# First layer's edge attention: three passes over all edges become one chunked stage

**Profiler page.** How to read it: one execution, slowest core, us unless ns; L and a number is a source line. 1 busy time by engine, 2 the same in 40 slices (tenths; PEclk the granted TensorE clock), 3 DMA queues, 4 the chain that set the end, 5 groups by cost and what they waited for, 6 DMA issues and landing times. The chain is left out here.

```text
span 3494.0 us, 61295 instructions
## 1 busy us (share of the span) xinstructions
PE 2215.2 (63%) x18013; PEld 1959.9 (56%) x18014; DVE 2100.4 (60%) x5067; ACT 359.1 (10%) x901; POOL 1662.1 (48%) x1676
## 2 busy tenths in 40 slices
PE   4399999985999844183686432615554833665664
PEld 2299999974999733173575322514542423554542
DVE  4588888887333373074587740624568824677876
ACT  0111111111000011000000010000002711111101
POOL 0177777730000003777775027777750067777710
PEclk9699999985555565555555555757667955777887
DMA  1266666641222304264563023625542654665640
GB/s 32 84 189 187 184 185 186 186 119 47 76 78 75 92 1 131 58 188 115 163 178 112 33 66 88 167 71 151 153 108 78 261 160 140 191 181 175 181 139 19
DMA packets 268485, 439.16 MB, mean 126 GB/s; under 512 B 50324, under 2 KB 156546, under 8 KB 264610
## 3 DMA queue, kind: packets, MB, share of 16 engines
q1 hardware_dynamic: 201762, 271.75, 24.7%
q0 software_dynamic: 66560, 165.39, 18.6%
HBM read 329.19 MB, written 107.76 MB: 125 GB/s over the span
## 5 line engine op out<-in xcount | busy, mean ns | idle before, releaser
L985 POOL DMA_INDIRECT rows<-gat_table,idx_src x832 | 815.3, 980 | 514.1 <-POOLq L1677 261.1
L695 POOL DMA_INDIRECT rows<-rel_src_table,idx x416 | 435.4, 1047 | 299.3 <-DVE idx L1314 153.9
L935 DVE TENSOR_TENSOR acc<-acc,psum 128x136 f32 (+1 forms) x1248 | 369.9, 296 | 171.7 <-DVE acc L935 43.3
L913 PE MATMUL psum<-rows,wide_a 128*128 128x136 f32 x1664 | 367.0, 388 | 50.6 <-issue 26.2
L913 PEld LDWEIGHTS psum<-rows,wide_a 128*128 128x128 f32 x1664 | 318.5, 277 | 62.3 <-issue 35.7
L671 PE MATMUL psum<-weighted,onehot 128*128 128x128 f32 x832 | 322.1, 491 | 0.2 <-DVE weighted L633 0.2
L1137 POOL DMA_INDIRECT x_nodes<-typed_table,idx_typed x212 | 203.8, 961 | 214.9 <-DMA h_t_spill<-h_t 150.6
L1092 PE MATMUL psum<-dst_parts,onehot_t 128*128 x2496 | 252.8, 178 | 38.2 <-DVE onehot_t L707 19.7
L808 PE MATMUL psum<-ident,h_nodes 128*104 128x128 f32 (+3 forms) x80 | 20.4, 424 | 404.2 <-DVE h_nodes L1066 387.7
L571 DVE TENSOR_TENSOR onehot<-iota,dst_local 128x512 bf16<-128x512 f32 (+1 forms) x209 | 143.8, 688 | 210.6 <-PE psum L673 210.2
L1092 PEld LDWEIGHTS psum<-dst_parts,onehot_t 128*128 128x128 bf16 x2496 | 212.8, 105 | 92.0 <-issue 45.0
(11 more groups left out here) (377 smaller groups left out, 4213.7 us busy)
## 6 DMA issues: line engine op xcount, KB each, us to landing
wide_a<-hot_rows SPq DMA_DIRECT2D x208, 256.0 KB
stash<-values SPq DMA_DIRECT2D x104, 256.0 KB
values<-stash SPq DMA_DIRECT2D x104, 256.0 KB, 2.7
hot_rows<-wide_a SPq DMA_DIRECT2D x104, 256.0 KB
onehot_t<-hot_t_rows SPq DMA_DIRECT2D x208, 128.0 KB
typed_table<-ring SPq DMA_DIRECT2D x25, 1024.0 KB, 3.9
edge_row<-dst_rows SPq DMA_DIRECT2D x106, 128.0 KB
edge_row<-relation_rows SPq DMA_DIRECT2D x106, 128.0 KB
```

The source lines that it names most:

```text
L695: nc.gpsimd.indirect_dma_start(out=rows[:, g, u, :], out_offset=None, in_=table[:, :], in_offset=bass.IndirectOffsetOnAxis(ap=idx[:, g * G ...
L913: last = nc.tensor.matmul(f.stages[n % len(f.stages)][:, (u % 2) * f.width:(u % 2 + 1) * f.width], f.onehot[:, q % HOT_RING, u, :], f.valu ...
L935: nc.vector.tensor_tensor(c.acc[:, windows[u], :], c.acc[:, windows[u], :], f.stages[n % len(f.stages)][:, (u % 2) * f.width:(u % 2 + 1) * ...
L985: nc.gpsimd.indirect_dma_start(out=rows[:, q % GAT_RING, u, 0:GAT_ROW], out_offset=None, in_=table[:, :], in_offset=bass.IndirectOffsetOnA ...
```

**Old kernel.**

| what | us |
|---|---|
| median of 3 runs (range) | 3498.59 (3497.7 to 3500.18) |
| the profiled execution, its own time / its span | 3495.78 / 3494.0 |
| scoring pass: first and last relation matmul (L1392) start at | 171.4 and 757.7 |
| softmax pass: between that and the first summing matmul at | 842.7 |
| summing pass: last matmul (L671) starts at | 1197.2 |

**Reference program.**

```python
pre_edge = hP1[dst] + hP2[src] + zP3[edge_type]
attn_e = leaky(pre_edge) @ y_w                       # 8 heads
m = jnp.maximum(attn_s, segment_max(attn_e, dst, num_segments=n))
e_e = jnp.exp(attn_e - m[dst])
denom = segment_sum(e_e, dst, num_segments=n) + e_s
t_e = hWc[src] + zWc[edge_type]
agg_e = segment_sum((e_e / denom[dst])[:, :, None] * t_e.reshape(-1, H, HD), dst, num_segments=n)
z_bar = segment_sum(z[edge_type], dst, num_segments=n) / jnp.maximum(deg, 1.0)[:, None]
```

**Patch.** The three passes become one stage, `attention_relational`, over the same five chunks. In turn k each engine goes through `relational_order(k)`: for seven turns a scoring group (ROWS) of chunk k alternates with one of seven steps of the softmax of chunk k-1, and the remaining scoring groups are then interleaved with the summing groups (SUMS) of chunk k-1. The logits are kept in two chunk buffers. The relation term of the scores is added by matmuls 512 columns wide, one set for each group. The relation counts move from the scoring to the summing group, and values, shares and counts of a step (344 columns) go through three rotating PSUM banks into one accumulator by one VectorE addition for each step. The one-hots for the sums are built in bfloat16, step by step, and ScalarE copies those of the values to float32. The head weights are applied to a group right after its value matmuls, no longer one group later. GpSimd, ScalarE and the loads are unrolled, and the node state is spilled to device memory and restored, because its space holds the scratch buffers.

```diff
-def edge_softmax(nc, c, heads):
...
-def pass_b(nc, c, heads):
...
-def attention(nc, c, heads, pass_a):
...
-def pass_a_relational(nc, c, table, z_parts, dst_parts, y_w, rel_count):
...
+ROWS, SUMS, SOFTMAX = range(3)
+SOFTMAX_STEPS = 7
+
+
+def relational_order(k):
+
+
+    ahead = list(range(chunk_groups(k)[0], sum(chunk_groups(k)))) if k < N_CHUNKS else []
+    behind = list(range(chunk_groups(k - 1)[0], sum(chunk_groups(k - 1)))) if k else []
+    turns = []
+    for step in range(SOFTMAX_STEPS if k else 0):
+        if ahead:
+            turns.append((ROWS, ahead.pop(0)))
+        turns.append((SOFTMAX, step))
+    marks = [((i + 0.5) / len(ahead), ROWS, q) for i, q in enumerate(ahead)]
+    marks += [((i + 0.5) / len(behind), SUMS, q) for i, q in enumerate(behind)]
+    return turns + [(kind, q) for _at, kind, q in sorted(marks)]
+
+
...
+    f.stored = [sem(f"stored{r}") for r in range(REL_ROWS)]
+    f.values_in = [sem(f"values_in{r}") for r in range(REL_LOADS)]
+    f.spilled, f.restored = sem("spilled"), sem("restored")
+    f.hots_ready, f.pre_ready = sem("hots_ready"), sem("pre_ready")
...
+def relational_softmax_vector(nc, c, f, dve, chain, k, step):
+
+    s0, n = CHUNKS[k]
+    logits = f.logits[k % 2]
+    if step == 0:
+        dve.wait_ge(f.logits_out, sum(chunk_groups(k)))
+        nc.vector.tensor_tensor(logits[:, :, 0:n], logits[:, :, 0:n],
+                                c.outside[:, s0:s0 + n].unsqueeze(1).to_broadcast([P, H8, n]), ALU.add).then_inc(f.masked, 1)
+    elif step in (1, 2):
+        half = step - 1
+        dve.wait_ge(f.turned, 2 * k + half + 1)
+        for h in half_heads(half):
+            last = nc.vector.tensor_tensor_scan(f.run[0:n, h, :], c.border[0:n, k, 0:P],
+                                                f.wide[0:n, (h % H4) * P:(h % H4 + 1) * P], -BIG, ALU.add, ALU.max)
+        last.then_inc(f.scanned, 1)
+        dve.wait_ge(f.scanned, 2 * k + half + 1)
+        for h in half_heads(half):
+            last = nc.vector.tensor_tensor_scan(f.seg_max[0:n, h, ::-1], c.border[0:n, k, 1:P + 1][:, ::-1],
+                                                f.run[0:n, h, ::-1], -BIG, ALU.add, ALU.max)
+        if half:
+            chain(last)
+            nc.vector.tensor_copy(f.edge_vals[0:n, 0], f.seg_max[0:n, :, 0])
+            nc.vector.tensor_copy(f.edge_vals[0:n, 1], f.seg_max[0:n, :, P - 1]).then_inc(f.edges_out, 1)
...
+    elif step == 4:
+        dve.wait_ge(f.carries_turned, k + 1)
+        chain(nc.vector.tensor_copy(f.carry_t[0:n].rearrange("p b h -> p (b h)"), f.small[0:n, 2 * P:2 * P + 2 * H8]))
+        for h in range(H8):
+            last = nc.vector.scalar_tensor_tensor(f.seg_max[0:n, h, :], c.not_first[0:n, k, :], f.carry_t[0:n, 0, h:h + 1],
+                                                  f.seg_max[0:n, h, :], ALU.add, ALU.max)
+        chain(last)
+        for h in range(H8):
+            last = nc.vector.scalar_tensor_tensor(f.seg_max[0:n, h, :], c.not_last[0:n, k, :], f.carry_t[0:n, 1, h:h + 1],
+                                                  f.seg_max[0:n, h, :], ALU.add, ALU.max)
+        last.then_inc(f.maxima, 1)
+    else:
...
+            def hots(q):
+                if q < groups_all:
+                    r = q % REL_HOTS
+                    dve.wait_ge(f.row_in[r], 32 * (q // REL_HOTS + 1))
+                    if q >= REL_HOTS:
+                        dve.wait_ge(f.rel_values, q - REL_HOTS + 1)
+                    for half in range(2):
+                        compare_row(nc, c, f.rel_hot_t[:, r, half], f.edge_row[0:HALF_RELS, r, 1], half)
+                    compare_row(nc, c, f.onehot_t[:, r], f.edge_row[:, r, 0]).then_inc(f.hots_ready, 1)
+
+            def prepare(q, k):
+                r, at = q % REL_HOTS, q * GROUP - CHUNK_AT[k]
+                if q >= REL_HOTS:
+                    dve.wait_ge(f.staged, GROUP * (q - REL_HOTS + 1))
+                for u in range(GROUP):
+                    s = q * GROUP + u
+                    last = nc.vector.tensor_scalar(f.onehot_b[:, r, u, :], c.iota_b[:, 0:P], c.dst_local[:, s:s + 1], None,
+                                                   ALU.is_equal)
+                last.then_inc(f.onehot_ready, 1)
+                for u in range(GROUP):
+                    s = q * GROUP + u
+                    nc.vector.tensor_scalar(f.rel_hot[:, r, u, :], c.iota_b[:], c.relation[:, s:s + 1], None, ALU.is_equal)
+                dve.wait_ge(f.values_in[q % REL_LOADS], 16 * (q // REL_LOADS + 1))
+                dve.wait_ge(f.exps_ready, 2 * k + 2)
+                rows = f.loaded[:, q % REL_LOADS, :, 0:D].rearrange("p u (h k) -> p u h k", h=H8)
+                nc.vector.tensor_tensor(rows, rows, f.shares[:, at:at + GROUP, 0:H8].unsqueeze(3).to_broadcast(
+                    [P, GROUP, H8, D // H8]), ALU.mult).then_inc(f.weighted_ready, 1)
+
+            def add_sums(q):
+                windows = group_windows(nc, c, dve, q)
+                for u in range(GROUP):
+                    n = q * GROUP + u
+                    dve.wait_ge(f.staged, n + 1)
+                    if n:
+                        dve.wait_ge(f.added, n)
+                    nc.vector.tensor_tensor(c.acc[:, windows[u], :], c.acc[:, windows[u], :],
+                                            f.stages[n % len(f.stages)][:, 0:REL_WIDTH], ALU.add).then_inc(f.added, 1)
+
+            hots(0)
+            chain(nc.vector.memset(c.acc[:], 0.0))
+            for k in range(N_CHUNKS + 1):
+                first, last_one = (chunk_groups(k - 1)[0], sum(chunk_groups(k - 1)) - 1) if k else (0, 0)
+                for kind, q in relational_order(k):
+                    if kind == ROWS:
+                        hots(q + 1)
+                        dve.wait_ge(f.sloped_ready, q + 1)
+                        leaky = f.leaky[:, q % 2]
+                        nc.vector.tensor_tensor(leaky, leaky, f.pre[q % 2], ALU.max).then_inc(f.leaky_ready, 1)
+                        dve.wait_ge(f.rel_values, q + 1)
+                        values = f.rows[:, q % REL_ROWS, :, D:2 * D]
+                        nc.vector.tensor_tensor(values, values, f.value.rearrange("p (u d) -> p u d", d=D),
+                                                ALU.add).then_inc(f.values_ready, 1)
+                    elif kind == SUMS:
+                        if q == first:
+                            prepare(q, k - 1)
+                        add_sums(q)
+                        if q < last_one:
+                            prepare(q + 1, k - 1)
+                    else:
+                        relational_softmax_vector(nc, c, f, dve, chain, k - 1, q)
 
...
-                    js = load_windows(nc, c, pe, q)
-
...
-                    for u in range(GROUP):
-                        last = nc.tensor.matmul(in_bank(count_banks[u // 2], u % 2, RELS), onehot[:, g, u, :],
-                                                rel_hot[:, g, u, :], start=True, stop=True)
-                    last.then_inc(counted, 1)
-
-                    pe.wait_ge(leaky_ready, before(q, 2))
-                    pe.wait_ge(gathered[g], t * (16 * GROUP) + 16 * GROUP)
-                    for u in range(GROUP):
-                        pre = in_bank(pre_banks[g % 2], u, P)
-                        nc.tensor.matmul(pre, rows[:, g, u, 0:D], c.ident[:], start=True, stop=False)
+            for k in range(N_CHUNKS + 1):
+                for kind, q in relational_order(k):
+                    if kind == ROWS:
+                        windows = group_windows(nc, c, pe, q)
+                        pre, r = f.pre[q % 2], q % REL_HOTS
+                        pe.wait_ge(f.hots_ready, q + 1)
+                        if q >= 2:
+                            pe.wait_ge(f.logits_out, q - 1)
                         for b in range(2):
-                            for k in range(3):
-                                nc.tensor.matmul(pre, z_parts[k][:, b, 0:D], in_bank(rel_hot_t[:, g, b], u, P), start=False, stop=False)
-                        for k in range(3):
-                            last = nc.tensor.matmul(pre, dst_parts[k][:, js[u], :], in_bank(onehot_t[:, g], u, P),
-                                                    start=False, stop=k == 2)
-                    last.then_inc(pre_ready, 1)
-
...
-                                last = nc.tensor.matmul(in_bank(value_banks[g % 2], u, D), in_bank(rel_hot_t[:, g, b], u, P),
-                                                        z_parts[k][:, b, D:2 * D], start=b + k == 0, stop=b + k == 3)
-                    last.then_inc(rel_values, 1)
-                    if g:
-                        score(t, g - 1)
-                score(t, RING - 1)
+                            for part in range(3):
+                                nc.tensor.matmul(pre, z_parts[part][:, b, 0:D], f.rel_hot_t[:, r, b], start=b + part == 0, stop=False)
+                        pe.wait_ge(f.gathered[q % REL_ROWS], 16 * GROUP * (q // REL_ROWS + 1))
```

(199 more changed lines are left out.)

332 lines of the change are left out of this document (82 added, 250 removed).

**After the run.** The kernel now needs 1.2% more time.

| what | before | after |
|---|---|---|
| median us (range), 4 runs each | 3499.0 (3497.7 to 3500.2) | 3541.8 (3540.5 to 3544.6) |
| ratio (95% interval) | | 1.0123 (1.0106 to 1.0141) |
| the profiled execution, its own time / its span | 3495.78 / 3494.0 | 3540.45 / 3538.7 |
| the first layer's reduction of the counts, the first operation behind the three passes, starts at | 1203.7 | 1246.7 |

The changed kernel is 1.2% slower, and nearly the whole difference lies in the stage that was changed: what follows starts 43.0 us later, and the span is 44.7 us longer.

A forecast was written before the change was run, and what follows sets the result against it. TensorE and VectorE were each to need about 6.5 us a pair, 7.3 with handovers; the stage's terms summed to 997 us, about 45 less than before, and 12 us was charged for the clock: 3465 us, range 3370 to 3550.

The forecast's parts named there:

- 54 lone summing groups, 254: Sum's term for summing groups without a scoring partner in the merged stage: 54 at 4.7 us each, 254 us.
- VectorE's additions: In a summing group: four additions of 344 columns, part of VectorE's 4.1 us, estimated from 355 ns for 200 columns.
- Handing over: Between engines within a group: a summing group alone put at 4.7 us, against about 4.1 us of VectorE work.
- The pairs: Scoring groups alternating with summing groups in the merged stage: 50 pairs, 365 us.
- the softmax with its 28 scoring groups: Merged stage: 28 scoring groups beside softmax steps at 7.2 us each, 202 us.
- the last softmax: Merged stage: the last softmax, put at 25 us.
- The three passes before: Scoring, softmax and summing in the kernel before: about 1040 us, from 171 us to 1197 us.
- The clock: Sparse stretches of the merged stage will not hold TensorE's clock 1.00; partly hidden behind VectorE, charged 12 us.
- The rival that was named: Mixed stretches: clock falls to about 0.75, TensorE needs nearly 9 us a pair, kernel near 3570 us; slower 0.25.
- Scoring alone: First chunk of the merged stage, scored without a partner: 26 groups at 5.8 us, 151 us.
- An undisturbed pair: One scoring and one summing group: about 6.5 us on each engine, put at 7.3 us with handovers.
- The eight narrow compares: In a summing group on VectorE: eight short compares within about 4.1 us, estimated from 361 ns for 512 columns.

**Why the prediction was wrong.**

The forecast was 3465 us, faster by about 34; the kernel became 43 us slower, at 3541.8, inside the range but on the other side.

**Main cause.** In the changed stage summing groups are interleaved with the scoring groups of the next chunk, and 54 of the 104 summing groups have no scoring group to alternate with. Such a lone group costs far more than a group of the old summing pass did. The five stretches with sums (four mixed with scoring, the last ten groups alone) take 199 + 199 + 173 + 114 + 58 = 743 us; less 50 undisturbed pairs of a scoring and a summing group at 7.85 us, 351 us are left for the 54 lone groups, 6.5 us each, with what they slow down in the pair behind. In the old pass, which summed in PSUM without VectorE, a group took 354 / 104 = 3.4 us at half clock. So the lone groups lose about 54 x 3.1 = 167 us. The change's gains are about 60 us of the softmax's 85 (hidden beside scoring groups) and 50 x (3.4 - 2.2) = 60 us in the pairs (a pair's 7.85 us less the 5.65 of scoring alone is 2.2); they do not cover that loss. The run that bears it out put the softmax back into the open, apart from the scoring groups: it makes 78 pairs and 26 lone groups instead of 50 and 54, and took 3481.6 us, 60 us less, though its softmax cost 18 us a chunk again.

**The step that failed** is the term "54 lone summing groups, 254", at 4.7 us each: 4.1 us of VectorE's work and 0.6 us for handing over. It was about 351 us.
- VectorE's additions were taken at their length. In the code each waits for the one before, and they start 0.73 us apart with 0.51 us of work: some 0.6 us a group that the estimate left out (no run took this wait away). VectorE's work alone is 4.6 us a group, as the run shows that prepares the groups two ahead (4.58 us).
- Handing over was put at 0.6 us. TensorE waits 2.8 to 3.9 us for the weighted values, and then VectorE waits 1.2 us for the first sum; 4.6 and 1.2 are the 5.8 us that the last ten lone groups take (58 us). Preparing the groups two ahead instead of one ahead took most of this away: a lone group fell to 4.6 us, and the kernel to 3486.3 us.
- The remaining 0.7 us, up to 6.5, is a difference and not a measurement. It fits what the lowered clock costs the pair behind a lone group (9.85 us instead of 7.85 in one place).

The pairs were put too low as well, 365 us against 50 x 7.85 = 393. The other way, the softmax with its 28 scoring groups was put at 202 us and took about 167, because VectorE does its steps while TensorE scores, and the last softmax took 17 us instead of 25. In all the stage takes about 1075 us, where the sum had 997 and 12 for the clock. The three passes before were put at 1040 us and took 1032 (171.4 to 1203.7), another 8 us of the missing saving.

**The clock** was charged 12 us, and keeping TensorE busy with idle matmuls in those waits was worth 50 (3492.0 us, the stretches with sums at 0.93 to 0.99 instead of 0.59 to 0.91). After each of the 54 waits of 2.8 to 3.9 us, all or the last of the next group's value sums ran at half clock (0.73 us and more instead of 0.43 to 0.51), and often part of the next scoring group's relation term did too. The Trainium skill, "TensorE: Matmul & The Clock Gate", section "HAM oscillation — how this bites in real kernels", tells of a kernel that fell back to half clock at every long wait between its bursts; this trace agrees. The rival that was named (the clock at about 0.75 in the mixed stretches too, 3570 us) was the right mechanism for part of it, in the lone groups and the pairs right behind them, and not in the undisturbed pairs. The gains of preparing two ahead and of the clock overlap and were not measured together, so they are not to be added.

**What was right.** Scoring alone: forecast 151 us for the first chunk, measured about 148. An undisturbed pair: 7.3, measured 7.85. VectorE's work for a sum counts fully only in the lone groups: leaving the relation counts out brought 90 us, not the 155 that it would bring if VectorE bounded in the pairs too; the edit also takes four matmuls a group from TensorE, so not all of the 90 need be VectorE's. The eight narrow compares were put at about 1.4 us a group (4.1 less four additions of 0.51 and 0.69 for the weighting) and take 1.4 to 1.5, for 1312 columns, where one compare of 512 columns takes 0.35. The Trainium skill, "VectorE: DVE Perf Modes", section "The TRN2 errata — SBUF-src ops pay a fixed extra latency per instruction", advises tiles of at least 512 elements, because each instruction pays a fixed cost; the trace agrees, with 263 ns a record at 128 columns and 271 at 200.

**What stays open** is why the old summing pass, in the same program, runs at full clock in some executions (196 us) and at half clock in others (354 us). Against the executions with the pass at full clock (about 3339 us) the changed kernel is 6% slower (3541.8 / 3338.8).

**What to carry to other kernels.**

When stages are overlapped, count the groups that have no partner, and cost these by the whole round between the engines that they then run alone. If partners are scarce, give them to the work that gains most from one: here a scoring group saved more beside a summing group than beside a softmax step. A stage that its engine finishes by itself at half speed can be cheaper than one spread over two engines that wait for each other.

**What the runs showed of the hardware.**

The same program can run the same pass at either level of TensorE's clock, and no run shows what decides it. In one execution of the kernel before, TensorE's records fill its summing pass for 354.00 of 354.00 us and the granted clock is 0.50, the 1.2 GHz level, over the pass; in another of the same program it was 1.00 (2.4 GHz) and the pass took 196 us. In front of both lay the same softmax pass of 85 us with TensorE busy a third of the time, at 0.50 to 0.55. The Trainium skill, "TensorE: Matmul & The Clock Gate", section "What's actually happening", lists full clock for a busy engine; the pass at 0.50 differs from that, and the measurement decides. The changed kernel showed one level only in its four executions.
